# Routing of a group in slots 0 to 5 instead of 1 to 7, its scatters from slot 6 on, and the last power ahead of nine scatters

### What does this kernel compute?

```python
x = x + cross_attention(layernorm(x), ctx)      # 16 heads, 4 KV heads, head size 128, RMS norm of q and k
h = layernorm(x)                                # "last layer norm", below LN2
scores = softmax(h @ w_cls.T)                   # 32 real experts and 32 empty ones
top8   = top_k(scores + bias, 8)
w      = scores[top8] / (sum + 1e-20) * 1.5
buf[expert, place] = h                          # at most 128 rows for each of 32 experts
y      = (silu(g) * u) @ w_down                 # g, u = split(buf @ w_gate_up)
out    = x + sum_k(w_real * y) * (1 + sum(w_empty))
```

### What was edited?

The routing steps of a group move to earlier slots: the last layer norm's statistics from slot 1 to slot 0, its power from GpSimd's slot 2 to slot 1, its transposes from slot 3 to slot 2, the logits from slot 4 to slot 3, and the selection from slots 5 to 7 to slots 4 and 5. The scatters of a group begin in slot 6 of the same pass instead of slot 0 of the next. For the group before the last, four are in slot (7, 6), three in (7, 7) and nine in (8, 1), behind the power of the last group.

```diff
--- before.py
+++ after.py
@@ -55,7 +55,9 @@
 NPROB = 4
 LN1_SLOT = 3
 
-SCATTERS = {0: (0, 2), 1: (2, 5), 2: (5, 7), 3: (7, 10), 4: (10, 12), 5: (12, 14), 6: (14, 16)}
+SCATTERS = {6: (0, 2), 7: (2, 5), 0: (5, 7), 1: (7, 10), 2: (10, 12), 3: (12, 14), 4: (14, 16)}
+SCATTERS_END = {(7, 6): (0, 4), (7, 7): (4, 7), (8, 1): (7, 16)}
+SENT_SLOT = 6
 
 ROW = H + 1 + E
 NACC = 3
@@ -423,7 +425,7 @@
                     mm.then_inc(cT_done, 1)
                     if isinstance(i, int) and i == -1:
                         columns()
-                if r == 3 and has(i - 1, NG):
+                if r == 2 and has(i - 1, NG):
 
                     pe.wait_ge(row_ready, i)
                     pe.wait_ge(q_split, units(U + AHEAD_Q - 1))
@@ -432,14 +434,14 @@
                             n = bb * C + c
                             mm = pe.transpose(q_ps[(r + AHEAD_Q) % 2][:, n * P:(n + 1) * P], rowbuf[:, bb, c * P:(c + 1) * P], ident[:, :])
                     mm.then_inc(xn2T_done, 1)
-                if r == 4 and has(i - 1, NG):
+                if r == 3 and has(i - 1, NG):
 
                     pe.wait_ge(xn2T_ready, i)
                     pe.wait_ge(kv_copied, units(U + AHEAD_Q))
                     for bb in range(GS):
                         mm = products(m0[:, bb * NE:(bb + 1) * NE], [(xn2T[:, bb, c, :], wclsT[:, c, :]) for c in range(C)])
                     mm.then_inc(logits_done, 1)
-                if r == 7 and has(i - 1, NG):
+                if r == 5 and has(i - 1, NG):
 
                     pe.wait_ge(sel_ready, i)
                     pe.wait_ge(kv_copied, units(U + AHEAD_Q))
@@ -463,7 +465,7 @@
                                       [(w[:, c, h * HD:(h + 1) * HD], t[:, c, :, :]) for c in range(C)
                                        for w, t in ((wq_h, xT_h), (wq_h, xT_l), (wq_l, xT_h))])
                     mm.then_inc(q_done, 1)
-                if has(U + AHEAD_Q, NU) and r not in (1, 3):
+                if has(U + AHEAD_Q, NU) and r not in (1, 2):
                     queries()
                 if has(U - 1, NU):
 
@@ -480,7 +482,7 @@
                                        start=(n == 0 and g1 == 0 and b1 == 0),
                                        stop=(n == len(terms) - 1 and g1 == NKV - 1), skip_group_check=True)
                     mm.then_inc(wo_done, 1)
-                if has(U + AHEAD_Q, NU) and r in (1, 3):
+                if has(U + AHEAD_Q, NU) and r in (1, 2):
                     queries()
                 if has(U + AHEAD_Q, NU):
                     W, rw = U + AHEAD_Q, (r + AHEAD_Q) % UPG
@@ -722,18 +724,18 @@
                             flat = "p b d -> p (b d)"
                             dve.scalar_tensor_tensor(x2[:, :, :].rearrange(flat), out_ps[:, :], OUT_DOWN,
                                                      xr[:, :, :].rearrange(flat), ALU.mult, ALU.add).then_inc(x2_ready, 1)
-                    if r == 1 and has(i - 1, NG):
-                        if point == 4:
+                    if r == 0 and has(i - 1, NG):
+                        if point == 6:
                             dve.wait_ge(x2_ready, i)
                             for bb in range(GS):
                                 ins = dve.bn_stats(st2[:, bb, :], x2[:, bb, :])
                             ins.then_inc(ln2_st, 1)
-                        if point == 5:
+                        if point == 7:
                             wait_apart(dve, ln2_st, i)
                             for bb in range(GS):
                                 ins = dve.bn_aggr(mv2[:, bb, :], st2[:, bb, :])
                             ins.then_inc(ln2_mv, 1)
-                    if at == (1, 6) and has(i - 1, NG):
+                    if at == (1, 0) and has(i - 1, NG):
                         dve.wait_ge(ln2_mv, i)
                         dve.tensor_scalar(ln_arg[:, 1, :], mv2[:, :, 1], LN_EPS, None, ALU.add).then_inc(ln2_arg, 1)
                     if at == (LN1_SLOT + 1, 5) and has(i + 2, NG):
@@ -754,7 +756,7 @@
                         flat = "p c b t -> p (c b t)"
                         dve.scalar_tensor_tensor(cT_l[:, :, :, :].rearrange(flat), m0[:, :], X_SCALE,
                                                  cT_h[:, :, :, :].rearrange(flat), ALU.mult, ALU.subtract).then_inc(cTl_ready, 1)
-                    if at == (2, 6) and has(i - 1, NG):
+                    if at == (1, 6) and has(i - 1, NG):
 
                         dve.wait_ge(ln2_pow, i)
                         for bb in range(GS):
@@ -763,7 +765,7 @@
                         ins.then_inc(row_ready, 1)
                         wait(dve, tok_step, i - 1)
                         dve.tensor_copy(rowbuf[:, :, H].bitcast(U32), tokf[:, :]).then_inc(tok_set, 1)
-                    if at == (3, 0) and has(i - 1, NG):
+                    if at == (2, 0) and has(i - 1, NG):
                         dve.wait_ge(tok_set, i)
                         dve.tensor_scalar(tokf[:, :], tokf[:, :], float(GS), None, ALU.add).then_inc(tok_step, 1)
                     if r == LN1_SLOT and has(i + 2, NG):
@@ -782,53 +784,51 @@
                             dve.wait_ge(ln1_mv, i + 3)
                             dve.tensor_scalar(ln_arg[:, 0, :], mv1[:, :, 1], LN_EPS, X_SCALE**-2, ALU.add,
                                               ALU.mult).then_inc(ln1_arg, 1)
-                    if at == (4, 3) and has(i - 1, NG):
+                    if at == (3, 3) and has(i - 1, NG):
                         dve.wait_ge(logits_done, i)
                         dve.tensor_copy(lg[:, :, :].rearrange("p b n -> p (b n)"), m0[:, 0:GS * NE]).then_inc(lg_ready, 1)
-                    if at == (4, 4) and has(i - 1, NG):
+                    if at == (3, 4) and has(i - 1, NG):
                         dve.wait_ge(lg_ready, i)
                         dve.tensor_reduce(nmx[:, :], lg[:, :, :], X_AXIS, ALU.max, negate=True).then_inc(nmx_ready, 1)
-                    if r == 5 and has(i - 1, NG):
+                    if r == 4 and has(i - 1, NG):
 
                         if point == 0:
                             dve.wait_ge(ex_ready, i)
                             routed(dve.reciprocal(rec[:, :], esum[:, :]))
-                        if point == 4:
+                        if point == 1:
                             route_step(1)
                             for bb in range(GS):
                                 ins = dve.tensor_scalar(sc[:, bb, :], ex[:, bb, :], rec[:, bb:bb + 1], None, ALU.mult)
                             routed(ins)
-                        if point == 5:
+                        if point == 2:
                             route_step(2)
                             for bb in range(GS):
                                 ins = dve.tensor_tensor(bs[:, bb, :], sc[:, bb, :], bias_sb[:, :], ALU.add)
                             routed(ins)
-                        if point == 6:
+                        if point == 3:
                             route_step(3)
                             for bb in range(GS):
                                 ins = dve.max(top8[:, bb, :], bs[:, bb, :])
                             routed(ins)
-                        if point == 7:
+                        if point == 4:
                             route_step(4)
                             for bb in range(GS):
                                 ins = dve.match_replace(rp[:, bb, :], top8[:, bb, :], bs[:, bb, :], -3.0e38)
                             routed(ins)
-                    if r == 6 and has(i - 1, NG):
-                        if point == 4:
+                        if point == 5:
                             route_step(5)
                             routed(dve.tensor_tensor(sel[:, :, :], rp[:, :, :], bs[:, :, :], ALU.not_equal))
-                        if point == 5:
+                        if point == 6:
                             route_step(6)
                             dve.tensor_copy(sel16[:, :, :], sel[:, :, 0:E]).then_inc(sel_ready, 1)
                             routed(dve.tensor_tensor(wsel[:, :, :], sc[:, :, :], sel[:, :, :], ALU.mult))
-                        if point == 6:
                             route_step(7)
                             dve.tensor_reduce(wz[:, :], wsel[:, :, E:NE], X_AXIS, ALU.add)
                             routed(dve.tensor_reduce(den[:, :], wsel[:, :, :], X_AXIS, ALU.add))
                         if point == 7:
                             route_step(8)
                             routed(dve.tensor_scalar(den[:, :], den[:, :], DEN_EPS, None, ALU.add))
-                    if r == 7 and has(i - 1, NG):
+                    if r == 5 and has(i - 1, NG):
                         if point == 0:
                             route_step(9)
                             routed(dve.reciprocal(rec[:, :], den[:, :]))
@@ -1044,13 +1044,18 @@
                 if r == LN1_SLOT + 1 and has(i + 2, NG):
                     pool.wait_ge(ln1_arg, i + 3)
```

(15 more changed lines are left out.)

### Where does the old version spend its time?

How to read it: one execution, slowest core, us unless ns; L and a number is a source line. 1 busy time by engine, 2 the same in 40 slices (tenths; PEclk the granted TensorE clock), 3 DMA queues, 4 the chain that set the end, 5 groups by cost and what they waited for, 6 DMA issues and landing times.

```text
span 587.9 us, 13236 instructions
## 1 busy us (share of the span) xinstructions
PE 476.4 (81%) x4203; PEld 407.3 (69%) x4203; DVE 445.0 (76%) x1391; ACT 386.0 (66%) x1348; POOL 362.6 (62%) x387
## 2 busy tenths in 40 slices
PE   2888999999999999999999999999873006898700
PEld 2576898898898889889888988988652004666500
DVE  3678897989999999999999999889893301444406
ACT  3589898888888788888878888888751102333200
POOL 2244454443688578668857866886876671777720
PEclk9899999999999999999999999999997556999955
DMA  6903998200530070020002001000800002788799
GB/s 189 305 20 108 271 350 261 82 2 1 168 113 2 8 224 7 0 79 7 0 7 73 7 0 45 8 1 6 253 6 29 7 7 82 116 142 136 107 257 346
DMA packets 56593, 56.27 MB, mean 96 GB/s; under 512 B 8114, under 2 KB 50905, under 8 KB 56548
## 3 DMA queue, kind: packets, MB, share of 16 engines
q1 hardware_dynamic: 45796, 49.37, 27.1%
q0 software_dynamic: 10752, 6.35, 7.8%
HBM read 35.84 MB, written 36.65 MB: 123 GB/s over the span
## 4 chain that ended last, share of the span: by engine, by line
PE 40%; DVE 25%; issue 12%; DMA 8%; POOL 5%; ACT 5%; SPq 2%; DVEq 1%; POOLq 0%
PE bank L373 22%; PE bank L479 8%; PE bank L517 5%; DVE prob L913 4%; POOL expert_rows L1022 4%; DMA token_sums<-q_parts 3%; DVE nb L922 2%; DMA q_parts<-expert_rows 2%; DVE oT_l L892 2%; PE bank L395 2%; DVE q_parts L938 2%; DVE pT_l L886 1%; DMA arena<-L_xattn_Wq 1%; PE bank L520 1%; DMA arena<-token_sums 1%
## 5 line engine op out<-in xcount | busy, mean ns | idle before, releaser
L1022 POOL DMA_INDIRECT expert_rows<-sendbuf,slot_idx x112 | 113.8, 1016 | 35.5 <-issue 29.7
L1034 POOL TENSOR_TENSOR norm<-norm_arg,mhalf 128x5 f32<-128x5 f32 x65 | 77.2, 1188 | 47.1 <-ACT k_sq L593 24.4
L1060 POOL TENSOR_TENSOR prob<-prob,rps 128x512 f32<-128x512 f32 x64 | 68.8, 1076 | 54.1 <-DVE rps L951 53.5
L637 ACT ACTIVATE prob<-prob,nb 128x128 f32<-128x128 f32 x256 | 99.4, 401 | 0.0
L373 PE MATMUL bank<-xT_h,arena 128*128 128x256 f16 x512 | 98.1, 279 | 0.5 <-DVE xT_l L750 0.5
L479 PE MATMUL bank<-wo_h,oT_h 128*128 128x256 f16 x256 | 69.9, 273 | 7.8 <-DVE oT_l L892 7.6
L517 PEld LDWEIGHTS bank<-ones,q_sq 128*128 128x128 f32 x512 | 66.7, 191 | 12.2 <-ACT q_sq L621 3.8
L913 DVE SCALAR_TENSOR_TENSOR prob<-bank,norm,mask_sb 128x128 f32<-128x128 f32 x256 | 71.4, 339 | 4.0 <-PE bank L373 3.9
L373 PE MATMUL bank<-xT_l,arena 128*128 128x256 f16 x256 | 71.5, 279 | 0.0
L479 PE MATMUL bank<-wo_h,oT_l 128*128 128x256 f16 x256 | 69.8, 273 | 0.0
L479 PE MATMUL bank<-wo_l,oT_h 128*128 128x256 f16 x256 | 69.8, 273 | 0.0
(11 more groups left out here) (147 smaller groups left out, 1319.1 us busy)
## 6 DMA issues: line engine op xcount, KB each, us to landing
arena<-token_sums SPq DMA_DIRECT2D x24, 256.0 KB, 6.9
expert_rows<-empty_row SPq DMA_DIRECT2D x1, 4624.0 KB, 20.9
q_parts<-expert_rows SPq DMA_DIRECT2D x32, 144.5 KB, 2.6
token_sums<-zeros SPq DMA_DIRECT2D x2, 2048.0 KB
arena<-L_ffn_w_gate_up SPq DMA_DIRECT2D x2, 1792.0 KB, 13.2
arena<-L_ffn_w_gate_up SPq DMA_DIRECT2D x2, 1280.0 KB, 20.7
xg<-x SPq DMA_DIRECT2D x8, 256.0 KB, 3.6
cg<-ctx SPq DMA_DIRECT2D x8, 256.0 KB, 3.4
```

Of the source, the lines that this page charges most:

```text
L637: ins = act_e.activation(p_h, p_h, ACT.Exp, bias=nb[r % 2][:, h:h + 1], accum_out=psm[r % 2][:, h:h + 1])
L1022: pool.indirect_dma_start(out=table, out_offset=bass.IndirectOffsetOnAxis(ap=idx[:, bb, k:k + 1], axis=0), in_=rows[:, bb, :], in_offset=N ...
L1034: pool.tensor_tensor(norm[:, (r + AHEAD_K - 1) % UPG, :], norm_arg[:, :], mhalf[:, :], ALU.pow).then_inc(norm_ready, 1)
L1060: pool.tensor_tensor(prob[n][:, :, :], prob[n][:, :, :], rps[k][:, :].rearrange("p (h o) -> p h o", o=1).to_broadcast([P, HPG, P]), ALU.mu ...
```

### How long did it take before?

| | us |
|---|---|
| median of 3 runs (589.66 to 592.26) | 591.78 |
| the profiled execution's own time | 589.69 |
| its span | 587.9 |
| busy: PE / DVE / ACT / POOL | 476.4 / 445.0 / 386.0 / 362.6 |
| from one residual sum (L723) to the next, 256.20 to 307.71 | 51.5 |
| one slot of group 0, without routing, on TensorE (score products at 79.67 and 85.65) | 5.98 |
| residual sum of the last group | 444.37 |
| last scatter of the last group | 486.35 |

### Faster or slower?

The edit cost 1.3% of the run time.

The changed kernel takes 598.52 us (median; 598.15 to 599.08) against 592.02 us: 6.5 us more, a ratio of 1.0129 with a 95% interval of 1.0098 to 1.016. That is slower by 1.3%, clear of the noise, and inside the predicted range of 584.5 to 602 us, which holds faster and slower kernels alike.

A forecast was written before the change was run, and what follows sets the result against it. VectorE and TensorE in turn were taken to bound the group loop, GpSimd's scatters the end. 591.8 + 9.6 (loop) - 6.8 (4.8 at the end, about 2 in the last attention group) = 594.6, say 595 us; range 584.5 to 602.

The forecast's parts named there:

- The loop: Loop over groups: packed slots 4 and 5 make each group some 1.6 us longer, +9.6 us over six full groups.
- 17.2 us for VectorE: Slots 4 and 5: 8.7 bare, 7.7 routing and 0.8 normalization on VectorE, against about 12.4 us on TensorE.
- 1.6 us a pass: Full group: 4.8 us of lag leaves 2.9 exposed; slots 0 and 1 lose about 0.8; some 1.6 us more.
- slots 6 and 7 stay at TensorE's pace: Loop, slots 6 and 7: light for VectorE after the change, but held to TensorE's 5.98 us a slot.
- slot 0 loses lag: Loop, start of a group: slots 0 and 1 together lose about 0.8 us of lag.
- The last attention group: Last attention group: GpSimd, without idle time before, has three scatters less ahead of its last multiply; about 2 us gained.
- The end: After attention: power runs at once, nine scatters of 1.28 us follow, last routing ready near 459.5; 4.8 us gained.
- fewer collisions: Rival, from slot 4: packed slots cost nothing net, only the end's gain stands, 585 us; chance 0.34 for faster by over 0.5%.

### Why was the prediction right in its direction, and where it missed?

The forecast was 595 us, slower by 3.0; measured were 598.5, slower by 6.5. The direction held and the time lay in the range; one of the three terms had the wrong sign, and another came near its size for about half of the reason, which is luck. (A slot is the stretch of one of the 64 attention units, eight to a group; a full pass is eight slots with the routing of the group before in them.)

**The main cause.** The change brings the routing forward into slots where VectorE has attention work to do, and the scatters into slots where GpSimd's multiply is awaited. In the profiled executions six full passes became 8.4 us longer and the last attention group 5.1 us; the end gave back 4.75. Two parts are shown by runs. With the selection alone packed into two slots of the old kernel, six passes took 314.1 us instead of 309.3: 4.8 us of the 8.4. With the selection of the last attention group alone put back to its old slots, that group took 33.24 us instead of 38.78. The remaining 3.6 us of the loop are put down to the scatters' new places, which is in part argued: no kernel was run with the change and no scatters in the loop. What speaks for it is that a pass of the changed kernel takes 52.47 us where only its slots 6 and 7 hold scatters and up to 53.25 where slots 0 to 4 do too, and that other portions of scatters, with nothing else changed, moved a pass to 54.20 or 53.09. Nor do the two parts simply add: with the selection spread over three slots again and the scatters one slot later, the pass with few scatters took 51.21 us, but the others 53.41.

**The loop, forecast +9.6 us, measured +8.4.** The forecast packed 7.7 us of routing and 0.8 of normalization into slots 4 and 5 and got 17.2 us for VectorE; they took 8.72 + 7.34 = 16.06. The step was right in kind and somewhat high. What it made of it, 1.6 us a pass, was twice too much: the selection packed by itself cost 0.82. One reason for the high 17.2 shows in the rows: the 7.7 us held stretched operations. `den`, two numbers per partition, took 1.35 us before and 0.25 after, when it met only the last 0.2 us of GpSimd's multiply. The line before, and the one after:

```profile
295.16 1.35 DVE L830 TENSOR_SCALAR den<-den 128x2 f32<-128x2 f32 x1 [0.16 <-DVE den L827]
```

```profile
290.40 0.25 DVE L830 TENSOR_SCALAR den<-den 128x2 f32<-128x2 f32 x1
```

The forecast also said that slots 6 and 7 stay at TensorE's pace of 5.98 us; they took 4.55 and 5.61, since VectorE had fallen behind and caught up there. And it said that slot 0 loses lag, where slot 0 grew from 4.95 to 7.06. There the layer norm's statistics had come in, and a chain over GpSimd: three scatters of 1.28 us in slot 7 stand ahead of its multiply and its power. With one of the three moved to slot 2, slot 0 took 6.58 us, and slots 1 and 2 took most of it back. With the next input's layer norm moved from slots 3 and 4 to 6 and 7, slot 4 lost 0.66 us, but GpSimd got a power more in slot 7, slot 0 grew to 7.89 us, and the kernel took 599.4. So in that kernel the relief for VectorE was lost again in slot 0, where VectorE sat idle behind GpSimd. The forecast did not price the scatters in the loop at all.

**The last attention group, forecast -2 us, measured +5.1.** Here the forecast's step failed: "GpSimd, which ran without idle time, also has three scatters less ahead of its last multiply: about 2 us more." GpSimd was relieved: after the change it waited 1.56 and 2.88 us for `rps`, VectorE's reciprocals, before its last two multiplies. But its being busy had not been the limit alone; the selection on VectorE, which the change packs together here as well, was given no cost in this group. In this group the scores of the last units are done by slot 4; slots 5 to 7 have no masking on VectorE and can be as short as 3.6 us, by the way over TensorE's transposes, ScalarE and back. Before, the selection lay in them nearly free. The change moved it to slots 4 and 5, which grew from 3.96 and 4.81 to 7.61 and 5.43 us, while VectorE sat idle in slots 6 and 7. The starts of slots 4, 5 and 6 before, then those of 4 to 6 after with the ends of 6 and 7:

```profile
426.22 0.69 DVE L892 SCALAR_TENSOR_TENSOR oT_l<-bank,oT_h 128x512 f16<-128x512 f32 x1 [0.82 <-ACT oT_h L643]
...
430.18 0.69 DVE L892 SCALAR_TENSOR_TENSOR oT_l<-bank,oT_h 128x512 f16<-128x512 f32 x1 [0.44 <-ACT oT_h L643]
...
434.99 0.68 DVE L892 SCALAR_TENSOR_TENSOR oT_l<-bank,oT_h 128x512 f16<-128x512 f32 x1
```

```profile
434.53 0.69 DVE L892 SCALAR_TENSOR_TENSOR oT_l<-bank,oT_h 128x512 f16<-128x512 f32 x1 [0.44 <-ACT oT_h L645]
...
442.14 0.68 DVE L892 SCALAR_TENSOR_TENSOR oT_l<-bank,oT_h 128x512 f16<-128x512 f32 x1
...
447.57 0.69 DVE L892 SCALAR_TENSOR_TENSOR oT_l<-bank,oT_h 128x512 f16<-128x512 f32 x1 [1.04 <-ACT oT_h L645]
...
451.11 0.69 DVE L892 SCALAR_TENSOR_TENSOR oT_l<-bank,oT_h 128x512 f16<-128x512 f32 x1 [2.10 <-ACT oT_h L645]
...
454.66 0.69 DVE L892 SCALAR_TENSOR_TENSOR oT_l<-bank,oT_h 128x512 f16<-128x512 f32 x1 [2.26 <-ACT oT_h L645]
```

In the same slot 4 the scaling `sc` met a multiply of GpSimd again:

```profile
435.38 1.90 DVE L801 TENSOR_SCALAR sc<-ex,rec 128x64 f32<-128x64 f32 x2
```

The two instructions took 1.90 us there, 0.41 in a steady pass. The kernel before had nearly the same meeting in this group (1.75 us, in slot 5), so it is no part of the difference worth naming. With the selection back in slots 5 to 7 of this group, slots 4 and 5 took 3.86 and 3.63 us.

**The end, forecast -4.8 us, measured -4.75.** The forecast had the power run at once, nine scatters of 1.28 us follow, and then the last group; the sum went by the rows and held. Behind the ninth scatter GpSimd waited another 0.74 us for the last routing, so at the very end VectorE's routing was the limit. Seven of the older scatters were sent before the last residual sum (447.30 to 455.97 us), as was said.

**Collisions.** The forecast named fewer collisions as the way to a faster kernel. In a steady pass `tokf` went from 1.30 to 0.23 us and `den` from 1.35 to 0.25; over the whole kernel the two take 11.0 us less, and VectorE's busy time fell by 4.9. It did not save the loop.

What stays open: how the 0.8 us by which a steady pass of the changed kernel is longer than its first divide between GpSimd's chain, operations that are stretched, and lag that a full pass hands on. Slot 0 takes 7.06 us in a steady pass and 6.38 ahead of all scatters, but the kernel before also has two values there, 4.95 and 5.98. No portions were tried that avoid both.

### What carries over to other kernels?

A step that is not urgent should lie where its engine waits for others: before moving work into a slot, read what the engine idles for there, also in the slots of the last, thinner pass. When several engines pass a unit around, price the move on every engine that follows: packing VectorE's work explains 4.8 of the loop's 8.4 us here, and the rest appeared with the scatters on GpSimd, which is not one of the busiest engines. And a look at the end of a kernel alone can promise 5 us where the six passes before it lose 8.

### What did the runs show of the hardware?

Some small operations of VectorE on SBUF are stretched to the end of a multiply of GpSimd that runs at the same time (128x512, 1.05 us): `ln_arg`, 128x2, 0.16 us alone, 1.70 with it; `sc`, two of 128x64, 0.41 and 1.26; `tokf`, 128x2, 0.15 and 1.30; the scaling into `rowbuf`, two of 128x256, 0.73 and 1.54. `ln_arg` and `tokf` had begun while the scatter ahead of the multiply was still being issued, 0.60 and 0.21 us before the multiply started, and ended behind it all the same. GpSimd can be the one that waits: the copy into `sendbuf` took 0.45 us where it began 0.12 us before a multiply, which then took 1.26 us itself; where the copy began 0.04 us after one, in the last attention group of the changed kernel, it took 1.32 us. `norm_arg`, which reads PSUM, took 0.15 us beside a multiply. A change of one scatter's slot is enough to make or end such a meeting. With the portions alone changed so that `sc` and `tokf` met it, a pass took 54.20 us instead of 53.25, slot 4, that of `sc`, grew by 1.1 us, and the kernel took 605.2 us instead of 598.5.

The Trainium skill, SBUF — State Buffer, section "Who interferes with whom", says that VectorE's second pair of ports is also GpSimd's only one and is locked for a whole instruction, and that `tensor_scalar`, copies and casts can take it. The four stretched operations agree with it: each is a `tensor_scalar`, and each ends within 0.25 us after the multiply. They are not the only kind: `slot_idx`, a `scalar_tensor_tensor` on SBUF of 128x16, took 1.04 us in the steady passes of every kernel, ending 0.03 us after a multiply, and 0.16 us in the last attention group.

The first scatter of the last group, which is the first from another tensor than the 112 before it, is followed by a pause: GpSimd stood 3.15 to 3.24 us before the second, in every kernel of this study, whether the first came at 464 or at 479 us. Between other scatters in a row it stood about 0.3 us. The cause was not looked into.
